# Growing butterfly mixes on GpSimd, half-size last steps, and shared group copies in a fused graph layer

**Profiler page.** The page is one execution under the profiler, slowest core; times in us unless marked ns, Lnnn a source line. Parts: engine busy times, 40 slices in busy tenths (PEclk is TensorE's granted clock), DMA queues, the critical chain, the costliest instruction groups (busy, mean ns, idle before and its releaser), DMA issues.

```text
span 322.1 us, 4695 instructions
## 1 busy us (share of the span) xinstructions
PE 304.2 (94%) x1964; PEld 214.1 (66%) x1964; DVE 249.9 (78%) x331; ACT 158.3 (49%) x179; POOL 23.6 (7%) x28
## 2 busy tenths in 40 slices
PE   8799989999998989999997899999999989999895
PEld 7346645774855666766776788777767776868563
DVE  3669993668897879999799886688879796646691
ACT  1164744533272618777795397466577225211030
POOL 1112000000000000000000295000000030000000
PEclk9999999999999999999999999999999999999999
DMA  8999997877957699989999402587887947000001
GB/s 290 389 393 419 389 351 273 295 281 274 435 179 279 230 385 431 419 330 383 437 373 337 194 2 70 142 293 292 326 328 276 253 192 259 4 0 2 0 0 49
DMA packets 8132, 82.55 MB, mean 256 GB/s; under 512 B 1136, under 2 KB 1776, under 8 KB 3248
## 3 DMA queue, kind: packets, MB, share of 16 engines
q1 hardware_dynamic: 7424, 80.48, 65.8%
q10 hardware_dynamic: 608, 1.37, 1.7%
q0 software_dynamic: 80, 0.41, 0.4%
HBM read 81.86 MB, written 0.39 MB: 255 GB/s over the span
## 4 chain that ended last, share of the span: by engine, by line
PE 69%; DVE 19%; DMA 6%; ACT 3%; issue 1%; SPq 0%; DVEq 0%
PE bank L564 11%; PE bank L566 11%; PE bank L565 10%; DVE part_lo L991 8%; PE bank L568 7%; PE bank L710 6%; DMA ring<-in_stream 6%; PE bank L904 3%; PE bank L735 3%; PE bank L575 3%; PE bank L799 2%; PE bank L878 2%; ACT U L278 2%; PE bank L894 2%; PE bank L854 1%
## 5 line engine op out<-in xcount | busy, mean ns | idle before, releaser
L425 ACT CAST part_hi<-ring 128x1024 fp32r<-128x1024 f32 x104 | 107.4, 1049 | 79.0 <-DMA ring<-in_stream 40.8
L991 DVE TENSOR_TENSOR part_lo<-ring,part_hi 128x1024 fp32r<-128x1024 f32 x104 | 125.3, 1240 | 13.0 <-ACT part_hi L425 11.4
L564 PE MATMUL bank<-part_hi,xT_hi 128*96 128x512 f32 x106 | 44.0, 415 | 3.5 <-DVE part_lo L991 1.8
L566 PE MATMUL bank<-part_hi,xT_lo 128*96 128x512 f32 x106 | 41.8, 394 | 0.0
L565 PE MATMUL bank<-part_lo,xT_hi 128*96 128x512 f32 x106 | 41.6, 392 | 0.0
L564 PEld LDWEIGHTS bank<-part_hi,xT_hi 128*96 128x96 f32 x106 | 17.1, 161 | 13.6 <-DVE part_lo L991 4.6
L568 PE MATMUL bank<-ring,fm 128*96 128x512 f32 x52 | 24.3, 592 | 0.0
L575 PE MATMUL bank<-ident 128*128 128x128 f32 x160 | 22.0, 299 | 1.6 <-POOL ident L361 1.6
L575 PEld LDWEIGHTS bank<-ident 128*128 128x128 f32 x160 | 21.3, 213 | 3.2 <-POOL ident L361 1.6
L564 PE MATMUL bank<-part_hi,z_hi 128*96 128x512 f32 x56 | 22.5, 401 | 0.0
L566 PE MATMUL bank<-part_hi,z_lo 128*96 128x512 f32 x56 | 22.1, 394 | 0.0
(11 more groups left out here) (189 smaller groups left out, 446.6 us busy)
## 6 DMA issues: line engine op xcount, KB each, us to landing
ring<-in_stream SPq DMA_DIRECT2D x32, 2048.0 KB, 9.0
early<-in_coef SPq DMA_DIRECT2D x4, 992.0 KB, 7.9
by_node<-in_ends ACTq DMA_DIRECT2D x1, 1248.0 KB, 7.2
bcs<-in_rows SPq DMA_DIRECT2D x3, 384.0 KB, 9.4
up_low<-in_coef SPq DMA_DIRECT2D x1, 1024.0 KB, 12.7
up_high<-in_coef SPq DMA_DIRECT2D x1, 1024.0 KB, 11.5
dn_low<-in_coef SPq DMA_DIRECT2D x1, 1024.0 KB, 7.6
dn_high<-in_coef SPq DMA_DIRECT2D x1, 1024.0 KB, 8.9
```

What stands on the lines that cost most here:

```text
L425: nc.scalar.copy(part_hi[:, n % NSPLIT, :], ring[:, slot_of(i), c * PART:(c + 1) * PART]).then_inc(hi_ready, 1)
L564: nc.tensor.matmul(b, lhs[1][:, tile, :], hi[:, cols], start=start, stop=False)
L566: mm = nc.tensor.matmul(b, lhs[2][:, tile, :], hi[:, cols], start=False, stop=stop)
L991: nc.vector.tensor_tensor(part_lo[:, n % NSPLIT, :], ring[:, slot_of(i), c * PART:(c + 1) * PART], part_hi[:, n % NSPLIT, :].bitcast(F32), ...
```

**Timings so far.**

- median of 3 runs: 325.99 us (325.78 to 326.72)
- profiled execution, its own time: 323.87 us
- its span in the trace: 322.1 us
- PE busy: 304.2 us, 94%
- DVE busy: 249.9 us, 78%
- ACT busy: 158.3 us, 49%
- POOL busy: 23.6 us, 7%
- TensorE clock granted, mean: 0.998

**Computes.**

```python
def butterfly(y, weights, dim):            # dim 4096, 12 stages
    for stage in range(weights.shape[0]):
        s = 2 ** stage
        nb = dim // (2 * s)
        yr = y.reshape(*lead, nb, 2, s)
        a, b = yr[..., 0, :], yr[..., 1, :]
        w = weights[stage].reshape(nb, s, 2, 2)
        na = w[..., 0, 0] * a + w[..., 0, 1] * b
        nb2 = w[..., 1, 0] * a + w[..., 1, 1] * b
        y = jnp.stack([na, nb2], axis=-2).reshape(*lead, dim)
    return y
h = jnp.einsum('bsd,dh->bsh', x, W_exp) + b_exp
h = butterfly(h, up_weights, D_HIDDEN)
h = jax.nn.gelu(h + up_bias, approximate=False)
h = butterfly(h, down_weights, D_HIDDEN)
y = jnp.einsum('bsh,hd->bsd', h, W_con) + b_con
```

**Modification.** GpSimd (POOL) grows the second half of the last stage of mix two, all of mix three, and mix four; VectorE grows mix one and the rest of mix two. The last eight groups of each step become two half steps of four. In the first up step the two half steps use banks 2, 3 and 0, 1 and do not wait for the third step's copies; in the other steps they use banks 2, 3 and 6, 7 in turn with the steps before. The copies of the first up step's fourth part go to VectorE and those of the last part to both engines; the copies of the turned groups (`B0`) alternate between VectorE and ScalarE. `V`, `by_node` and `z_lo` lie elsewhere in SBUF, so the copies into `V` no longer wait for mix three and for the first stage of mix four. Fewer dummy matmuls stand before the turns (6 for 10).

```diff
-        STEP = (6, 2, 6, 2)
+        FIRST = ((0, 8, 6), (8, 8, 6), (16, 8, 6), (24, 4, 2), (28, 4, 0))
+        STEP = ((0, 8, 6), (8, 8, 2), (16, 8, 6), (24, 4, 2), (28, 4, 6))
...
-                    sp.wait_ge(composed, 2)
+                    sp.wait_ge(up_high_grown, 1)
                     coef(3)
...
+            pool.wait_ge(composed, 2)
+            pool.wait_ge(lo_ready, split_no(GNN_SLABS + EXP_SLABS, 0))
+            grow(nc.gpsimd, 1, STAGES - 1, slice(NT // 2, NT)).then_inc(up_high_grown, 1)
+            pool.wait_ge(coef_in[2], 32)
+            for s in range(1, STAGES):
+                grow(nc.gpsimd, 2, s).then_inc(dn_low_grown, 1)
+                if s < STAGES - 1:
+                    pool.wait_ge(dn_low_grown, s)
+            pool.wait_ge(centered, 4)
+            pool.wait_ge(bias_in, 16)
+            nc.gpsimd.tensor_tensor(x[:], x[:], bcs[:], ALU.add).then_inc(con_biased, 1)
             pool.wait_ge(coef_in[3], 32)
-            pool.wait_ge(lo_ready, split_no(GNN_SLABS + EXP_SLABS, 0))
             for s in range(1, STAGES):
                 grow(nc.gpsimd, 3, s).then_inc(dn_high_grown, 1)
...
             evac_up1(2)
-            evac_up1(3)
-
-            act.wait_ge(composed, 3)
-            act.wait_ge(dn_high_grown, 1)
-            for m in range(4):
+            evac_up1(4, range(1))
+
+            def evac_up2(m):
                 act.wait_ge(up2_done, m + 1)
-                take_step(by_place, m, STEP[m], 0, nc.scalar.copy).then_inc(up2_read0, 1)
+                take_step(by_place, STEP[m], 0, nc.scalar.copy).then_inc(up2_read0, 1)
+
+            for c in range(1, 8, 2):
+                if c == 7:
+                    evac_up2(0)
+                act.wait_ge(up2_turned, c + 1)
+                nc.scalar.copy(B0[:, 4 * c:4 * c + 4, :],
+                               bank[UPT[c]][:, 0:4 * T].rearrange("p (k t) -> p k t", t=T)).then_inc(up2_fm1, 1)
+            for m in range(1, len(STEP)):
+                evac_up2(m)
...
             def up1(m):
-                pe.wait_ge(exp_fm, 2 * m + 2)
+                pe.wait_ge(exp_fm, chunks(FIRST[m]))
                 if m == 0:
                     pe.wait_ge(composed, 1)
+                elif m < 3:
+                    pe.wait_ge(up1_read0, 2 * m)
                 else:
-                    pe.wait_ge(up1_read, 2 * m)
-                first_step(m, B1, up_low, 6).then_inc(up1_done, 1)
+                    pe.wait_ge(exp_tok, 8)
+                first_step(FIRST[m], B1, up_low).then_inc(up1_done, 1)
...
             up1(2)
             exp_turn(7)
             up1(3)
+            up1(4)
...
-                elif n % 4 == 2:
-                    compose(k, 5, slice(NT // 4, NT))
-                elif n == 7:
-                    for s in (1, 2, 3, 4):
-                        compose(2, s)
-            compose(2, 5, slice(0, NT))
+                    compose(k, 5, slice(0, first))
+                elif n == 2:
+                    compose(k, 5, slice(first, NT))
+
+            def evac_up1(m, halves=range(2)):
+                dve.wait_ge(up1_done, m + 1)
+                for h in halves:
+                    take_step(by_group, FIRST[m], h, nc.vector.tensor_copy).then_inc(up1_read1, 1)
+
+            evac_up1(3)
+            evac_up1(4, range(1, 2))
...
-            for c in range(8):
+            for c in range(0, 8, 2):
+                if c == 6:
+                    evac_up2(0)
                 dve.wait_ge(up2_turned, c + 1)
                 nc.vector.tensor_copy(B0[:, 4 * c:4 * c + 4, :],
...
```

More of the change, by code:

```diff
@@ L151, in phase @@
                 return [space.enter_context(nc.sbuf_tensor(name, shape, dt)) for name, shape, dt in tensors]
-        MIX = (("up_low{}", [P, NT, GRP]), ("early0{}", [P, EARLY]), ("early1{}", [P, EARLY]),
+        MIX = (("early0{}", [P, EARLY]), ("early1{}", [P, EARLY]),
                ("up_high{}", [P, NT, GRP]), ("dn_low{}", [P, NT, GRP]), ("dn_high{}", [P, NT, GRP]))
@@ L158, in mixes @@
             return [(name.format(n), shape, F32) for name, shape in MIX[skip:]]
-        up_low, early0, early1, up_high, dn_low, dn_high, near, near_key, _, fm, fm_hi, fm_lo = phase(
+        early0, early1, up_high, dn_low, dn_high, near, near_key, _, fm, fm_hi, fm_lo = phase(
             *mixes(""),
@@ L167, in program @@
             ("fm_lo", [P, 2, KD * T], F32R))
-        mix = (up_low, up_high, dn_low, dn_high)
         early = (early0, early1)
@@ L178, in program @@
             ("probs_by_source", [T, HEADS, T], F32))
-        *_, B0, B1, U = phase(
+        *_, B0, U, B1, up_low = phase(
             *mixes("_2"),
             ("B0", [P, NT, T], F32),
+            ("U", [P, HID], F32),
             ("B1", [P, NT, T], F32),
[L184 to L191, removed]
-            ("z_hi", [P, NT, T], F32R))
[L193 to L198, removed]
+            ("up_low", [P, NT, GRP], F32))
+        mix = (up_low, up_high, dn_low, dn_high)
+        *_, V = phase(
+            *mixes("_2v"),
+            ("B0_2v", [P, NT, T], F32),
+            ("U_2v", [P, HID], F32),
+            ("V", [P, HID], F32))
+        z_lo, by_node, _, z_hi = phase(
+            ("z_lo", [P, NT, T], F32R),
+            ("by_node", [P, 2, NT * GRP], F32),
+            ("between_2b", [P, 2 * EARLY + 3 * NT * GRP - NT * T - 2 * NT * GRP], F32),
+            ("z_hi", [P, NT, T], F32R))
+        lr_hi, lr_lo, alpha, scaled, node_fm, _, _, hot_by_node, edge_rhs, msg = phase(
             ("lr_hi", [T, 2 * G1], F32R),
@@ L203, in program @@
             ("node_fm", [P, 2, T], F32),
+            ("between_3", [P, NT * T - 4 * G1 - 2 * H1 * T - 2 * BANK - 2 * T], F32),
+            ("by_node_3", [P, 2, NT * GRP], F32),
+            ("hot_by_node", [P, 2, NT * GRP], F32R),
+            ("edge_rhs", [P, LT, H1, T], F32),
             ("msg", [P, 2, EL], F32))
@@ L249, in program @@
         exp_turned, exp_fm = sem("exp_turned"), sem("exp_fm")
-        up1_done, up1_read = sem("up1_done"), sem("up1_read")
-        up2_turned, up2_fm = sem("up2_turned"), sem("up2_fm")
+        up_high_grown, dn_low_grown = sem("up_high_grown"), sem("dn_low_grown")
+        up1_done, up1_read0, up1_read1 = sem("up1_done"), sem("up1_read0"), sem("up1_read1")
+        up2_turned, up2_fm0, up2_fm1 = sem("up2_turned"), sem("up2_fm0"), sem("up2_fm1")
         up2_done, up2_read0, up2_read1 = sem("up2_done"), sem("up2_read0"), sem("up2_read1")
@@ L274, in program, with take_step @@
         block = ctx.enter_context(nc.Block())
-        def take_step(to, m, pair, x, copy):
-            return copy(to[0:T, 8 * m:8 * m + 8, x, :],
-                        bank[pair + x][0:T, :].rearrange("p (n c) -> p n c", n=8))
+        def take_step(to, step, x, copy):
+            g0, n, pair = step
+            return copy(to[0:T, g0:g0 + n, x, :],
+                        bank[pair + x][0:T, 0:n * GRP].rearrange("p (n c) -> p n c", n=n))
         def groups(c):
@@ L392, in _ @@
                     pool.wait_ge(dn_high_grown, s)
[L393 to L396, removed]
+            pool.wait_ge(bias_in, 32)
+            pool.wait_ge(con_biased, 1)
+            nc.gpsimd.tensor_tensor(x[:], x[:], bcs[:], ALU.add).then_inc(con_biased, 1)
             root(3)
@@ L470, in _ @@
                             split_until(2 * j + 3, 1 + g)
-            def evac_up1(m):
+            def evac_up1(m, halves=range(2)):
                 act.wait_ge(up1_done, m + 1)
-                for h in range(2):
-                    take_step(by_group, m, 6, h, nc.scalar.copy).then_inc(up1_read, 1)
+                for h in halves:
+                    take_step(by_group, FIRST[m], h, nc.scalar.copy).then_inc(up1_read0, 1)
             for n in range(EXP_SLABS):
@@ L504, in evac_dn1 @@
                 act.wait_ge(dn1_done, m + 1)
-                take_step(by_group, m, STEP[m], 0, nc.scalar.copy).then_inc(dn1_read0, 1)
+                take_step(by_group, STEP[m], 0, nc.scalar.copy).then_inc(dn1_read0, 1)
             for c in range(8):
@@ L510, in _ @@
                     evac_dn1(c - 6)
-            evac_dn1(2)
-            evac_dn1(3)
+            for m in range(2, len(STEP)):
+                evac_dn1(m)
             act.wait_ge(dn_high_grown, STAGES - 1)
@@ L704, in exp_turn, with first_step @@
                 mm.then_inc(exp_turned, 1)
-            def first_step(m, fm_in, by, pair):
-                for g in range(8):
+            def first_step(step, fm_in, by):
+                g0, n, pair = step
+                for g in range(n):
                     for x in range(2):
@@ L710, in first_step, with chunks @@
                         mm = nc.tensor.matmul(bank[pair + x][0:T, g * GRP:(g + 1) * GRP],
-                                              fm_in[half, 8 * m + g, :], by[half, 8 * m + g, :], start=True, stop=True)
+                                              fm_in[half, g0 + g, :], by[half, g0 + g, :], start=True, stop=True)
                 return mm
+            def chunks(step):
```

(88 more changed lines are left out.)

**After the run.** Change in run time: +0.38%.

The changed kernel took 327.25 us (median of 20 runs, 325.36 to 329.9) against 325.46 us for the kernel before: a ratio of 1.0038, 95% interval 1.002 to 1.0056. By the ratio it is slower by about 1.2 us (the medians lie 1.8 us apart); 323.2 us, faster, was forecast.

A forecast was written before the change was run, and what follows sets the result against it. The prediction took a relay of waits between TensorE and the copying engines to bound the kernel, with TensorE-bound contraction behind it. Savings of 2.65 + 0.4 = 3.05 us, less 0.25 us held back, gave 323.2 us, range 321.9 to 324.9.

The forecast's parts named there:

- Where it would act: Around the change: a relay of waits between TensorE and the copying engines sets the end; savings there shift the whole rest.
- 2.65 us saved in the first up step: Up-mix, first part: last groups no longer wait for the third step's copies; copies end at about 175.6, not 178.25.
- VectorE, which no longer grows half of mix two and mix three in between, ends at about 175.6: Up-mix, first part: VectorE takes three four-group copies, ScalarE one, at an estimated 0.55 us each.
- I hold back 0.25 us for engines that disturb one another: Allowance against the summed saving of 3.05 us, for engines disturbing one another: 0.25 us.
- Half steps save 0.2 us each: Ends of the second up step and the first down step: 0.2 us saved at each, 0.4 us in all.
- 1.5 + 1.34 us before against 1.34 + 0.75 + 0.7 us after: Ends of second up and first down steps: matmuls and copy before; copy waited for, then 0.75 + 0.7 us after.
- The risk that was named: GpSimd beside busy VectorE runs 1.4 times as long, mix four comes at 203.5, kernel takes 327.0 us; slower 0.05.

**Why the prediction was wrong.**

The kernel got slower by 0.4% (1.0038) because GpSimd's first multiplication, with its operands in SBUF, was placed beside VectorE's splits, which read two tensors from SBUF. Of four splits one took 3.40 us instead of 1.22, so the bias that the half steps of the first up step wait for came 2.3 us late; TensorE idled 2.24 us for it, and behind that gap its granted clock was 0.52 from 176 to 183 us. With GpSimd's start moved behind the splits, and all else of the change left in, the kernel took 322.88 us, 0.9906 of before. With only the gap filled by dummy matmuls it took 325.22 us (0.9978). So the late bias costs 0.72% and the clock 0.6%, together more than the 0.94% that the change saves without them. One such multiplication added to the old kernel made it slower by 0.8%.

**Where it would act: right.** The prediction read the chain as a relay between TensorE and the copying engines, with everything behind it shifted as a whole. From the second turn of `U` to the end it is 120.84 us before and 120.80 after.

**2.65 us saved in the first up step: right in mechanism and size, but only without the collision.** That the last groups no longer wait for the third step's copies shortened the stretch from the third up step to the turn of `U` from 7.30 to 4.54 us, by 2.76 us, once GpSimd began later. In the change as it was made that stretch took 8.30 us. The failed step is "VectorE, which no longer grows half of mix two and mix three in between, ends at about 175.6": it counted the work taken from VectorE and not what GpSimd's taking it over does to VectorE.

**"I hold back 0.25 us for engines that disturb one another": the term that was mis-sized.** Against the kernel with GpSimd later it is 1.0038 - 0.9906 = 1.3%, some 4.3 us with the clock. GpSimd's prices had been read where VectorE mostly copies from PSUM. There the traces show no collision: the largest multiplication of mix three took 4.56 us beside such copies after GpSimd was moved, the same as mix four's before, and a copy of 96x512 by VectorE took 1.34 us beside it and 1.32 us with GpSimd idle. The trace of the kernel before had the collision in a row that was not looked for, at the one place of that kernel where GpSimd works on a large SBUF tensor beside a split:

```profile
23.03 2.84 POOL L384 TENSOR_TENSOR x<-x,bcs 96x1024 f32<-96x1024 f32 x1 [6.61 <-DMA bcs<-in_rows]
23.55 3.40 DVE L991 TENSOR_TENSOR part_lo<-ring,part_hi 128x1024 fp32r<-128x1024 f32 x1
```

An addition that takes 2.35 us later in that trace takes 2.84 here, and a split of 1.22 us takes 3.40. The Trainium skill gives a reason in "SBUF — State Buffer", section "SBUF: two separate sides": GpSimd and VectorE share one pair of SBUF ports under an exclusive lock, held for a whole instruction, and a VectorE operation with two SBUF inputs contends for it with a GpSimd operation that reads SBUF. The traces agree to 0.2 us: GpSimd's 2.37 us counted from 170.72, where the long split follows the one before it, give 173.09 (it ended at 173.03), and 1.22 us from there give 174.31 (the long split ended at 174.12).

**Half steps save 0.2 us each: wrong in sign, small.** With whole steps in their place, and GpSimd later in both kernels, the second up step and the first down step with their turns took 0.18 and 0.27 us less by the traces; the times (0.9897 against 0.9906 of before) don't resolve it. The prediction's own terms, 1.5 + 1.34 us before against 1.34 + 0.75 + 0.7 us after, gave 0.05 us and not 0.2. What they lacked shows in the chain after: the last half step takes 0.91 us, not 0.75, and starts 0.25 us behind the copy that it waits for.

**The risk that was named: the wrong engine.** The way to the slow side was given as GpSimd running 1.4 times as long and mix four coming late, at 203.5 us (1.4 times the 24 us of work, from 169, is 202.5). Beside the splits GpSimd did run about that much longer: its first multiplication took 3.22 us for 2.37, the next four 6.84 us for 5.00. But mix four was grown 9.7 us before its use. It was VectorE, on the path, that was held up, and the path paid.

**The clock was not in the sum at all.** In the profiled execution of the kernel before the granted clock is 1.00 around the change, although TensorE idles there too. In that of the changed kernel, after the 2.24 us gap, the half steps took 2.82 us (1.57 with the gap filled) and the first three turns 0.85 us each (0.49 to 0.55 at full clock). In the 20 runs of the changed kernel a lower clock goes with a longer time: the ten with a mean clock of 0.989 to 0.990 took 327.17 to 329.9 us, the ten with 0.993 to 0.995 took 325.36 to 327.65 us. But it is not shown that the clock sets the two kernels apart. The nineteen runs of the kernel before that were measured beside the experiments had mean clocks of 0.988 to 0.995 as well, at 324.69 to 327.33 us; the profiled execution of it, with 0.998 and 323.87 us, was faster than all of them. So that kernel mostly loses clock too, at a place that no trace shows, and the 0.6% is what the clock costs the changed kernel, measured against itself with the gap filled.

**322.88 us, close to the 323.2 forecast: in part luck.** The ratio of 0.9906 is a gain of 3.1 us where 2.8 us was forecast. By the traces the first up step gained 2.76 us and the two stages behind it lost 0.32 and 0.33 us, which leaves 2.1 us. Five of the six runs had a mean clock of 1.00, none of those nineteen of the kernel before more than 0.995, so some of the rest may be clock won back; no run separates it.

**What to carry to other kernels.**

Before work is moved to GpSimd, list what VectorE does in that stretch: here operations with two SBUF inputs and GpSimd's instructions took turns, whole instruction by whole instruction, while copies from PSUM went on undisturbed. So place GpSimd's work beside PSUM copies, even if it starts later: here some 3.4 us of waiting won 1.3%. And price a delay on TensorE's path together with the clock that it may lose behind the gap, which here was nearly as much again. Read the granted clock of several runs, too: the one profiled execution of the kernel before was faster than every other run of it, and hid that this kernel mostly ran at a lower mean clock.

**What the runs showed of the hardware.**

- A VectorE subtraction of 128x1024 with two SBUF inputs takes 1.22 us alone and 3.40 us behind a GpSimd multiplication of 128x1024; that takes 2.37 us alone and 3.22 us beside the subtractions.
- With gaps of 2.24 and 3.63 us on TensorE the granted clock from 176 to 183 us, at and behind the gap, was 0.52 and 0.51; a gap filled with 18 dummy matmuls (2.13 us) left it at 1.00. In the one profiled execution of the kernel before, shorter gaps (1.64 and 0.83 us around its last up step) did not lower it; whether they do in its other runs, whose mean clock was 0.988 to 0.995, is not known.
